# A two-layer gated cross-attention kernel: the second layer rewritten as one stepwise program

**Trace summary.** The page is one execution under the profiler, slowest core; times in us unless marked ns, Lnnn a source line. Parts: engine busy times, 40 slices in busy tenths (PEclk is TensorE's granted clock), DMA queues, the critical chain, the costliest instruction groups (busy, mean ns, idle before and its releaser), DMA issues.

```text
span 3022.0 us, 59720 instructions
## 1 busy us (share of the span) xinstructions
PE 2384.9 (79%) x17754; PEld 1942.4 (64%) x17754; DVE 1885.0 (62%) x4712; ACT 1606.1 (53%) x4535; POOL 1065.0 (35%) x1284
## 2 busy tenths in 40 slices
PE   4688888887888885996778777878778777877787
PEld 3566666666666664996556666666566656765676
DVE  4567677777667774332566566656665676556666
ACT  4465655655665651332655655456545654565454
POOL 3244444444444442223431433134313431243222
PEclk9889999989899997998889888888788888987898
DMA  3444433333333442776000000000000000000000
GB/s 112 137 109 117 123 108 105 98 98 98 98 98 103 125 118 91 228 232 176 18 21 4 16 21 21 14 7 21 21 17 3 21 21 21 0 21 21 21 0 8
DMA packets 315240, 202.94 MB, mean 67 GB/s; under 512 B 29312, under 2 KB 301248, under 8 KB 315200
## 3 DMA queue, kind: packets, MB, share of 16 engines
q1 hardware_dynamic: 301088, 156.56, 18.8%
q0 software_dynamic: 14112, 45.90, 5.1%
HBM read 172.23 MB, written 33.69 MB: 68 GB/s over the span
## 4 chain that ended last, share of the span: by engine, by line
issue 54%; POOL 20%; PE 12%; DVE 8%; ACT 3%; SPq 1%; POOLq 1%; DMA 0%; DVEq 0%; ACTq 0%
POOL er L813 6%; POOL xs L743 4%; POOL ab L775 3%; POOL rst L682 2%; PE PD L1761 2%; PE PA L1775 2%; PE PD L1775 2%; DVE v_sb L1073 2%; DVE xn_F L1031 1%; DVE cmp_b L1244 1%; ACT kT L875 1%; DVE nw L1068 1%; DVE prob L1262 1%; POOL x L788 1%; POOL rst L680 1%
## 5 line engine op out<-in xcount | busy, mean ns | idle before, releaser
L813 POOL TENSOR_TENSOR er<-er,rrc 128x480 f32<-128x480 f32 x256 | 248.7, 986 | 806.4 <-DVE rrc L1201 806.1
L930 ACT ACTIVATE er<-er,nmx 128x120 f32<-128x120 f32 x1024 | 390.1, 383 | 108.1 <-DVE nmx L1186 107.7
L897 ACT ACTIVATE er<-er,zk 120x128 f32<-120x128 f32 x1024 | 308.5, 387 | 176.6 <-DMA er<-scratch 176.1
L1676 PE MATMUL PA<-ident,er 128*120 128x128 f32 x1024 | 183.2, 317 | 155.2 <-POOL er L813 155.2
L1561 PE MATMUL PD<-pT_hid,v_sb 120*64 120x128 f32 x3584 | 263.4, 295 | 7.2 <-DVE pT_hid L1130 4.5
L1676 PEld LDWEIGHTS PA<-ident,er 128*120 128x120 f32 x1024 | 124.2, 154 | 195.7 <-POOL er L813 170.2
L1561 PEld LDWEIGHTS PD<-pT_hid,v_sb 120*64 120x64 f32 x3584 | 209.7, 146 | 37.5 <-issue 8.7
L935 ACT ACTIVATE pT_hid<-PA 120x512 f32<-120x512 f32 x256 | 146.5, 585 | 151.7 <-PE PA L1676 151.7
L1591 PE MATMUL PD<-kT,qT 64*128 64x120 f32 x1024 | 173.4, 318 | 34.2 <-DVE x L1426 17.4
L1570 PE MATMUL PM<-wout_sb,oT 128*128 128x128 f32 x1024 | 147.0, 290 | 59.5 <-DVE oT L1139 59.2
L930 ACT ACTIVATION_READ_ACCUMULATOR er<-er,nmx 128x1 f32 x1024 | 193.2, 189 | 0.0
(11 more groups left out here) (303 smaller groups left out, 6677.1 us busy)
## 6 DMA issues: line engine op xcount, KB each, us to landing
er<-scratch SPq DMA_DIRECT2D x256, 240.0 KB, 5.5
ab<-scratch SPq DMA_DIRECT2D x256, 128.0 KB
ws<-w_all POOLq DMA_DIRECT2D x74, 384.0 KB, 3.4
xs_in<-xs SPq DMA_DIRECT2D x75, 128.0 KB, 3.2
ys<-ys_sb SPq DMA_DIRECT2D x74, 128.0 KB, 2.2
x_in<-x SPq DMA_DIRECT2D x16, 256.0 KB
x_kept<-x SPq DMA_DIRECT2D x16, 256.0 KB
x_in<-x_kept SPq DMA_DIRECT2D x16, 256.0 KB, 2.8
```

Of the source, the lines that this page charges most:

```text
L813: pool.tensor_tensor(blk, blk, rrc[:, n % RING, :].unsqueeze(2).broadcast_to([128, HB, SC]), ALU.mult).then_inc(pnorm, 1)
L897: last = nc.scalar.activation(row, row, ACT.Tanh, bias=zk[:, head:head + 1])
L930: last = nc.scalar.activation(row, row, ACT.Exp, bias=nmx[:, n % RING, i:i + 1], scale=DH ** -0.5, accum_out=rsm[:, n % RING, i:i + 1])
L1676: last = pe.transpose(dst[0:SC, i * S:(i + 1) * S], er[:, n % RING, i * SC:(i + 1) * SC], ident[:])
```

**Old kernel.**

| | before |
|---|---|
| median of three runs | 3020.43 us |
| profiled execution, its own time | 3023.61 us |
| span of its profile | 3022.0 us |
| PE busy | 2384.9 us (79%) |
| DVE busy | 1885.0 us (62%) |
| ACT busy | 1606.1 us (53%) |
| POOL busy | 1065.0 us (35%) |
| mean granted TensorE clock | 0.879 |

**Task.**

```python
# layer 1; x is the output of layer 0
q = layernorm(x)
Q = (q @ Wq + bq)    # 16 heads of 64;  K, V = ctx @ Wk + bk, ctx @ Wv + bv
scores = Q @ K.T / sqrt(64), masked (padding and causal)
x = x + tanh(g_xattn[1]) * (softmax(scores) @ V) @ Wo + bo  # gated as a whole
h = layernorm(x)
scores = sigmoid(h @ gate_w.T)               # 8 experts in 4 groups of 2
# best 2 of 4 groups by the sum of their scores, cw: weights of the 4 experts left,
# divided by their sum, times 2.5
routed = sum over e of cw[e] * (silu(h @ Wg[e]) * (h @ Wu[e])) @ Wd[e]   # 128 -> 64 -> 128
x = x + tanh(g_ffn[1]) * (routed + (silu(h @ Wg_s) * (h @ Wu_s)) @ Wd_s)
```

**Modification.** Layer 1 becomes one stepwise program of 25 steps for a group. In the steps of the attention of group t stand the feed-forward of group t - 1 (rows turned, router, gate and up products, weights, down products) and the projections of group t + 1. The first trip has no feed-forward, the last no projections, and the last group's feed-forward follows alone (FX).

The routing weight is no longer applied to each expert's output: the weights are transposed, written to DRAM, read back spread over the 64 rows of each expert, and multiplied by GpSimd into the hidden units. So both experts of a unit are summed in one down product of 128 columns. Silu becomes a tanh of half the gate: (tanh(g/2) + 1) * g * u, with 0.5 in the down weights. The queries are scaled by -1/8 as they are copied, so that a minimum of the scores gives the bias of the exponential directly. Seven of eight head outputs go to VectorE's banks, where there were six.

```diff
-D_HALVES = 6
+D_HALVES = 7
+STEPS = 25
+UNIT_AT = {5: 0, 6: 1, 8: 2, 10: 3, 12: 4}
+DOWN_AT = {17: (0, 1, 2), 19: (3, 4)}
+QK_AT = {17: (0,), 18: (1,), 19: (2,), 20: (3,), 22: (4,), 24: (5, 6, 7)}
+V_AT = {19: (0,), 20: (1,), 21: (2, 3), 23: (4,)}
...
-    (G - 1, [("G", 1), ("L1", 0), ("QA", 1), ("R1", 0), ("QB", 1), ("F1", 0)]),
-    (1, [("L1", G - 1), ("R1", G - 1), ("F1", G - 1)]),
+    (1, [("G", 1), ("CF", 0)]),
+    (G - 2, [("G", 2), ("C", 1)]),
+    (1, [("CL", G - 1), ("FX", G - 1)]),
...
+            def s_c(g, at):
+                if not front(at):
+                    return
+                sp.wait_ge(weighed, at("weighed", 1))
+                sp.wait_ge(d_done, at("d_done", d_job(at, "CW") + 1))
+                sp.dma_start(cw_rows[g], cwT).then_inc(cw_written, 16)
+                sp.wait_ge(cw_written, at("cw_out", 32))
+                rows = cw_rows[g].rearrange("(u r b) q -> r u (b q)", r=2, b=NB)
+                for half in range(2):
+                    pair = slice(2 * half, 2 * half + 2)
+                    for p in range(2):
+                        sp.dma_start(cwb[64 * p:64 * p + 64, pair, :],
+                                     rows[p, pair].unsqueeze(0).broadcast_to([64, 2, T])).then_inc(cw_loaded[half], 16)
...
-                    if n == 13 and at.section == ATTN1:
-                        p_ln(at.before(), 7)
+                    if tail(at):
+                        if n == 1:
+                            gather(at.before())
+                        if n == 6:
+                            combine(at.before())
+                        if n == 10:
+                            p_ln(at.before(), 7)
+                    if front(at) and 11 <= n < 10 + U1:
+                        weigh(at, n - 10)
...
-                nc.vector.tensor_reduce(rmx[:, n % RING, :], blk, AX_X, ALU.max).then_inc(rmax, 1)
-                dve.wait_ge(rmax, at("rmax", r0 + 1))
-                nc.vector.tensor_scalar(nmx[:, n % RING, :], rmx[:, n % RING, :], -DH ** -0.5, None, ALU.mult).then_inc(rmax, 1)
+                nc.vector.tensor_reduce(nmx[:, n % RING, :], blk, AX_X, ALU.min).then_inc(rmax, 1)
...
+            def swish(at, u):
+                ...
+                nc.vector.scalar_tensor_tensor(tg[0:parts, u % 2, :], tg[0:parts, u % 2, :], 1.0, gate[0:parts, :],
+                                               ALU.add, ALU.mult).then_inc(d_done, 1)
+                ...
+                nc.vector.tensor_tensor(hid1[u][0:parts, :], up[0:parts, :], tg[0:parts, u % 2, :], ALU.mult).then_inc(d_done, 1)
...
+            def v_c(g, at):
+                for s in range(EARLY, STEPS):
+                    if s < BLK:
+                        masked_scores(at, s, d_job(at, "S", s))
+                    ...
+                    if front(at):
+                        if s % 2 == 1 and s in UNIT_AT:
+                            swish(at, UNIT_AT[s])
+                        if s % 2 == 1 and s - 1 in UNIT_AT:
+                            swish(at, UNIT_AT[s - 1])
+                        if s == 7:
+                            router1(at)
+                            router1_groups(at)
+                        if s == 8:
+                            router1_experts(at)
+                        if s == 9:
+                            turned_weights(at)
...
-            def v_f1(g, at):
-                    ...
-                                    step = nc.vector.scalar_tensor_tensor(tile, y[:, b, r, :], cw1[:, 2 * part + b, e:e + 1],
-                                                                          tile, ALU.mult, ALU.add)
...
+            def units_down(at, units):
+                ...
+                for b in range(NB):
+                    for u in units:
+                        w, rows = (U1 - 1, 64) if u == 0 else (u - 1, 128)
+                        last = pe.matmul(dst[:, b * D:(b + 1) * D], hid1[u][0:rows, b * S:(b + 1) * S], w1d_sb[0:rows, w, :],
+                                         start=(u == units[0]), stop=(u == units[-1]))
+                last.then_inc(d_full, 1)
+
+            def t_c(g, at):
+                for s in range(EARLY, STEPS):
+                    if s < BLK and s % 2 == 0:
+                        ...
+                        query_scores(s // 2, d_bank(at, d_job(at, "S", s)), d_bank(at, d_job(at, "S", s + 1)))
+                    if front(at) and s == 3:
+                        turn_rows1(at)
+                    if front(at) and s == 4:
+                        router1(at)
+                    if T_LAG <= s < BLK + T_LAG:
+                        ...
+                    if front(at) and s in UNIT_AT:
+                        gate_up(at, UNIT_AT[s])
+                    if front(at) and s == 9:
+                        turn_weights(at)
+                    if front(at) and s in DOWN_AT:
+                        units_down(at, DOWN_AT[s])
+                    if tail(at):
+                        if s == 15:
+                            ...
+                        if s < STEPS - 1:
+                            for m in QK_AT.get(s, ()):
+                                project_pair(at, m, a_job(at, "Q", m), at("lo", 1 if front(at) else 0))
+                            for j in V_AT.get(s, ()):
+                                values(at, d_job(at, "V", j), (wv_hi, wv_lo), j)
+                    ...
```

More of the change, by code:

```diff
@@ L30 @@
 NORM2_MIN = 1e-19
-MASKED = -1e30
+MASKED = 1e30
 ROUTE_SCALE = 2.5
@@ L204, in s1_job, with a_job, d_job, front @@
 def s1_job(n):
[L206 to L235, removed]
+    return 5 - (QM - 2) + n
+def a_job(at, *name):
+    return WOVEN[at.stage()][0][name if len(name) > 1 else name[0]]
+def d_job(at, *name):
+    return WOVEN[at.stage()][1][name if len(name) > 1 else name[0]]
+def front(at):
+    return at.stage() in ("C", "CL", "FX")
+def tail(at):
+    return at.stage() in ("CF", "C")
 def flamingo_kernel(nc, x, ctx_in, mask, g_xattn, g_ffn, ln_gamma, ln_beta, w_in, w_out, b_out,
@@ L351, in flamingo_kernel @@
         ends = sb("ends", [128, E], I32)
+        ws_flat = ws[:].rearrange("p r w n -> p (r w n)")
+        cwb = ws_flat[:, 0:(U1 - 1) * T].rearrange("p (u t) -> p u t", u=U1 - 1)
+        cwT = qrowT[0:NB * E, :]
+        tg = ys_sb[:].rearrange("p (u h) r d -> p u (h r d)", u=2)
+        hid1 = [xs_in[:].rearrange("p (u h) r d -> p u (h r d)", u=2)[:, k, :] for k in range(2)]
+        hid1 += [xsT[:].rearrange("p h t -> p (h t)"), ws_flat[:, 4 * T:5 * T], ws_flat[:, 5 * T:6 * T]]
         xg, yg, xc = x_in, ab, x1
@@ L441, in flamingo_kernel @@
         route, gate_ready, route1, gate1_ready = sem("route"), sem("gate_ready"), sem("route1"), sem("gate1_ready")
-        added = sem("added")
+        tanh1_ready = sem("tanh1_ready")
+        cw_written, weighed = sem("cw_written"), sem("weighed")
+        cw_loaded = [sem(f"cw_loaded{i}") for i in range(2)]
         out_written = sem("out_written")
@@ L814, in p_l1, with p_fx @@
                                        ALU.mult).then_inc(pnorm, 1)
[L815 to L818, removed]
-                    if n == 13 and at.section == ATTN1:
-                        p_ln(at.before(), 7)
-                p_ln(at, 6)
+                    if tail(at):
[7 more added lines that the diff above has]
+                        weigh(at, n - 10)
+                p_ln(at, 6)
+                if tail(at):
+                    pool.wait_ge(m_done, at("m_done", M_JOBS[at.stage()]))
+                    pool.wait_ge(comb, at("comb"))
+                    pool.tensor_tensor(x2[:], xc[:], bias1_sb[:].unsqueeze(1).broadcast_to([128, NB, D]), ALU.add).then_inc(xb_ready, 1)
+            def p_fx(g, at):
+                for u in range(1, U1):
+                    weigh(at, u)
             def p_f0(g, at):
@@ L921, in gate1, with half_tanh @@
                 nc.scalar.activation(gth1[:], lgt1[:], ACT.Tanh, scale=0.5).then_inc(gate1_ready, 1)
[L923 to L925 removed]
+            def half_tanh(at, u):
+                parts = 64 if u == 0 else 128
+                if u >= 2:
+                    act.wait_ge(d_done, at("d_done", d_job(at, "U", u - 2) + 1))
+                job = d_job(at, "G", u)
+                act.wait_ge(d_full, at("d_full", job + 1))
+                nc.scalar.activation(tg[0:parts, u % 2, :], PD[0:parts, at.bank("d_done", D_BANKS, job), :], ACT.Tanh,
+                                     scale=0.5).then_inc(tanh1_ready, 1)
@@ L926, in a_l1, with a_c @@
+            def a_c(g, at):
+                for s in range(1, STEPS):
+                    if s <= BLK:
                         n = s - 1
-                        act.wait_ge(rmax, at("rmax", 2 * (n - EARLY) + 2))
+                        act.wait_ge(rmax, at("rmax", n - EARLY + 1))
                         for i in range(HB):
                             row = er[:, n % RING, i * SC:(i + 1) * SC]
-                            last = nc.scalar.activation(row, row, ACT.Exp, bias=nmx[:, n % RING, i:i + 1], scale=DH ** -0.5,
```

(113 more changed lines are left out.)

348 lines of the change are left out of this document (173 added, 175 removed).

**Outcome.** Run time went down by 3.7%.

The changed kernel takes 2909.61 us, the median of four runs (2905.43 to 2915.38), against 3022.35 us for the kernel before beside it. The ratio is 0.9633 with a 95% interval of 0.9606 to 0.9660. It is faster, by about 113 us; a gain of 235 us was forecast. The profiled execution has a span of 2913.8 us; spans and rows of it are compared with those of the profiled 3022.0 us before.

A forecast was written before the change was run, and what follows sets the result against it. TensorE was taken to bound the second layer: 96.0 - 11 (gaps) - 4 (work) = 81 us a group, saving 225 us in fifteen trips, plus 10 us from the end trips: 3020 - 235 = 2785 us, range 2690 to 2895 us.

The forecast's parts named there:

- TensorE bounds layer 1 and its gaps are what can be won: Second layer: TensorE fullest engine at 79% busy; of 96.0 us a group, about 76 us matmuls and 20 us gaps.
- the work shrinks by 4 us a group: Routed down products, half as wide at 128 columns for 256: 8.0 us a group becomes an estimated 4 us.
- 11 of TensorE's 20 us of gaps a trip go: TensorE's gaps in a group of the second layer: 11 of the 20 us were expected to go.
- The two waits that were to shrink: Transposes waiting for GpSimd's normalisation, 9.1 us a group; shared expert's down matmul waiting for VectorE in the router, 5.0 us.
- holds up the scores instead: Router on VectorE, put in the middle of the attention steps, would now delay the scores; no size given.
- the first and last trips bring another 10 us: Lighter first and last trips, mostly cancelled by the serial feed-forward behind the last group: 10 us more saved.
- The strongest way to the other side: Four rotating PSUM banks: TensorE waits for VectorE every step, 100 us a group, about 3070 us; chance of slower 0.07.

**Why the gain was half of the forecast.**

**The main cause.** The change moves the router of layer 1, 20 short VectorE instructions a group, from a place where GpSimd is idle into steps in which GpSimd normalises, gathers and combines. The prediction gave its new place no price. Measured, it takes 13.1 us a group, not 5.0, because its instructions with two SBUF operands, and its small scalings from SBUF to SBUF, are held while GpSimd computes: a comparison of 0.22 us took 4.49 behind four normalisations. TensorE then waits about 6 us a trip at the transpose of the routing weights and works around this wait at a granted clock of 0.50. With one operand of each such instruction kept in PSUM, and nothing moved, the kernel took 2788.7 us against 2909.6, and the router 5.5 us.

The Trainium skill, on the page "SBUF — State Buffer", section "Who interferes with whom", says that a VectorE instruction with two SBUF inputs contends with a GpSimd instruction that reads SBUF and not with one that only writes it, and that a `tensor_scalar` can enter a mode that contends with GpSimd. The runs agree: with GpSimd additions of SBUF operands put beside the router of the kernel before, comparisons took 0.96 to 1.07 us for 0.22 and the kernel 3089.8 us against 3024.1; with memsets beside it the comparisons kept 0.22 us and only TENSOR_SCALARs grew, one from 0.17 to 1.55 us.

**Step by step.**

- That TensorE bounds layer 1 and its gaps are what can be won was right: with the router left out of the changed kernel, TensorE's share of a stretch went to 90% (684.56 of 760 us) and the kernel to 2740.6 us.
- That the work shrinks by 4 us a group was nearly right. TensorE's busy time (the first number behind the length) was 601.07 / 760 of a trip of 99.0 us in the middle of the stage, 78.3 us, and is 619.54 / 760 of 90.4 us, 73.7 us; of that the routed down products gave 2.6 us, 8.0 before less (15.6 + 15.6 + 12.4) / 8 = 5.4 after. The windows, before and after:

```profile
1900.00:2660.00 760.00, 601.07 (x4138) 484.74 (x4136) 477.93 (x1330) 410.54 (x1318) 232.03 (x248) 0.85 0.06 16
```

```profile
1900.00:2660.00 760.00, 619.54 (x4514) 501.50 (x4515) 533.93 (x1121) 417.02 (x1450) 325.70 (x326) 0.83 0.11 29
```

- That 11 of TensorE's 20 us of gaps a trip go was the step that failed. They fell from 20.7 to 16.7 us. The two waits that were to shrink gave the 11: the one for GpSimd behind the gather fell from 9.1 to 3.0 us a trip, and the 5.0 us at the shared down product went. But the held router put about 6 us at the weights' transpose, and a wait of 1.7 us for the normalised rows of the feed-forward came besides. With the router's operands in PSUM TensorE's share was 678.26 of 760 us: of a trip of about 82 us in the middle of the stage, 8.8 us of gaps, about what was forecast.
- That the router now "holds up the scores instead" was foreseen, and left without a price. This is the term that was mis-sized: nothing in the sum, about 6 us of TensorE's wait a trip when measured. Averaged over 15 trips a group took 86.6 us, not 81; with the PSUM operands it took 78.9.
- That the first and last trips bring another 10 us was wrong in sign. What follows the last group's combination (the addition of its gathered results) grew from 148.3 to 175.9 us. TensorE is busy there for 134.6 us, where it was 120.3, so about half of the growth is idle time. The feed-forward left alone at the end now runs through a transpose, a trip of the weights to DRAM and back, and four weighings before its down products; TensorE waits 7.7 us there for a weighing and 2.6 us for another. The rest was not taken apart. The waits stand in brackets:

```profile
2894.43 1.49 PE L1844 MATMUL PD<-w1d_sb,xs_in 64*128 64x128 f32 x4 [7.71 <-POOL xsT L875]
...
2907.11 3.21 PE L1844 MATMUL PD<-w1d_sb,ws 128*128 128x128 f32 x16 [2.63 <-POOL ws L875]
```

- The strongest way to the other side was that TensorE waits in every step for VectorE, which drains four banks in order, and that a group takes 100 us. It had the right engine and, in the router's steps, the right wait: the wait at the weights' transpose ends with the scores that stand behind the router on VectorE and free the bank. But it came once a trip and not in every step, and what made VectorE late was the hold: with the router's operands in PSUM this wait fell from 53.5 to 5.7 us in 760 us of the stage. Moving the weights' transpose two steps later left the time at 2911.9 us; the wait went to the next bank of scores.

In the two profiled executions: 141.2 us from the trips, less 27.6 at the end and 5.4 ahead of the first combination, are 108.2 us, the difference of the spans. Of the 126.8 us that are missing to 235, 225 - 141.2 = 83.8 lie in the trips and 10 + 33.0 = 43.0 at the two ends. That the run with the PSUM operands, 2788.7 us, comes so near to the 2785 forecast is partly luck: its trips gave 256.8 us (1440.6 - 1183.8) and not 225, and its ends took 24.3, where 10 were to be won.

**What stays open.** Spreading the gather gave 25 us by itself; on top of the PSUM operands, together with rows normalised earlier, it gave nothing. Each further shift of a wait moved it to another bank in the same dozen steps, where VectorE is nearly full; that VectorE's work in these steps is the next limit was read from the traces and not tested. How much of the 121 us that the PSUM operands gave is the wait itself and how much the lower clock around it was not taken apart. Three more VectorE instructions with two SBUF inputs, outside the router, grew when they came to stand beside GpSimd's weighings: from 0.66, 0.66 and 0.69 to 1.72, 1.32 and 1.18 us, 2.2 us a group together. The run with the PSUM operands left them so, and what they cost was not tested.

**What to carry to other kernels.**

When short VectorE work is moved into a stretch where GpSimd is busy, price it by its operands and not by its duration where it came from. Here an instruction with two inputs from SBUF waited for whole GpSimd instructions that read SBUF, and a scaling from SBUF to SBUF for GpSimd's memsets too; a burst of GpSimd work held a comparison of 0.2 us for 4.5. One operand in PSUM, where a few columns are free, took the cost away here without moving anything. And a serial rest that a loop leaves at its end shows waits that the loop had work to cover: here 7.7 and 2.6 us.

**What was not expected of the hardware.**

The hold was not bounded by one GpSimd instruction. Beside a steady row of additions each comparison waited about 1 us, the length of one, but behind a backlog one waited 4.49 us, through four normalisations, and another, a comparison of 128x256, reached 8.1 us in the changed kernel, through eight GpSimd instructions in a row. And with nothing but memsets on GpSimd, VectorE's tiny scalings of 128x4 and 128x16 were still held, for 3.33 and 2.45 us in the places looked at.
